# Expert stage: up products a tile ahead on four banks, a copy of W1 alone, row ids on VectorE

### What does this kernel compute?

```python
def _L0_ffn_ref(x, gate_w, gate_b, W1, b1, W2, b2):
    ...
    probs = jax.nn.softmax(xf @ gate_w + gate_b, axis=-1)
    top2_vals, top2_idx = jax.lax.top_k(probs, 2)
    cw = zeros((N, 8)).at[arange(N)[:, None], top2_idx].add(top2_vals)
    for w1, bb1, w2, bb2, we in experts:        # a scan in the reference
        h = gelu(xf @ w1 + bb1)                 # 128 -> 256
        acc = acc + we[:, None] * (h @ w2 + bb2)  # 256 -> 128
    ...
x = x + _L0_gnn_ref(_layernorm(x), adj, ...)
x = x + _L0_ffn_ref(_layernorm(x), ...)
```

### Which lines change?

Every tile's up products now run one tile ahead of its down products, on four banks (`UPS`); the down products keep two banks in place of four. VectorE copies only the 256 columns of W1. TensorE reads W2 and b2, ScalarE b1 and VectorE the row's weight at an address made from a register, so each of the three engines reads the packed word, which holds two tiles' pairs (`PAIR`) in place of four. VectorE loads two words per two tiles, one for the tiles that it combines and one for those that it stages. The row ids are made by one VectorE add, straight into the integer tile, between the two combines.

```diff
@@ -45,6 +45,8 @@
     TILES = (N + PAIRS * (P - 1)) // P
     TURN = 8
     WORD = 4
+    PAIR = 2
+    UPS = 4
     PREPARE = 4
     LEAD = 2
     FULL = (TILES - PREPARE) // TURN
@@ -290,6 +289,12 @@
             for j in range(TILES - FULL * TURN):
                 tile(FULL, j)
 
+
+        def load_experts(eng, k, j, lead):
+
+            word = k * (TURN // PAIR) + (j + lead + LEAD) // PAIR
+            both = eng.value_load(packed_i[0:1, bass.ds(word, 1)], min_val=0, max_val=2 ** (6 * PAIR) - 1)
+            return [[(both >> (6 * i + 3)) & 7, (both >> (6 * i)) & 7] for i in range(PAIR)]
 
         @block.sync
         def _(sp):
@@ -347,7 +352,7 @@
                     if a.after(TURN):
 
                         sp.wait_ge(combined, 2 * (a.n - TURN + 1))
-                        sp.wait_ge(ids_made, 2 * (a.n - TURN + 1))
+                        sp.wait_ge(ids_made, a.n - TURN + 1)
                         settle(sp)
                     sp.dma_start(XR[a.slot][:], rows_dram[bass.ds(value, P), :]).then_inc(row_in[a.slot], 16)
 
@@ -440,22 +445,12 @@
             def place(k, j):
 
                 a = Tile(k, j)
-                pool.wait_ge(row_in[a.slot], 16 * (a.turn + 1))
-                if a.after(TURN):
-                    pool.wait_ge(y_out[a.slot], 16 * a.turn)
-                settle(pool)
-                pool.tensor_tensor(number_of[:], XR[a.slot][:, ID:ID + 1], hide[:, bass.ds(a.n + LEAD, 1)],
-                                   ALU.add).then_inc(ids_made, 1)
-                pool.wait_ge(ids_made, 2 * a.n + 1)
-                settle(pool)
-                pool.tensor_copy(row_id[a.slot][:], number_of[:]).then_inc(ids_made, 1)
-                pool.wait_ge(ids_made, 2 * (a.n + 1))
+                pool.wait_ge(ids_made, a.n + 1)
                 pool.wait_ge(combined, 2 * (a.n + 1))
                 settle(pool)
                 pool.indirect_dma_start(out, bass.IndirectOffsetOnAxis(ap=row_id[a.slot][:], axis=0), Y[a.slot][:], None,
                                         bounds_check=N - 1, oob_is_err=False).then_inc(y_out[a.slot], 16)
 
-            pool.wait_ge(table_made, 2)
             turns(pool, place)
 
 
@@ -559,17 +554,16 @@
 
             act.activation(warm[:], minus_half[:, 0:1], ACT.Gelu)
 
-            def gelu(k, j, x_):
+            def gelu(k, j, x_, expert):
 
                 a = Tile(k, j)
-                u = a.unit(x_)
+                u, i4 = a.unit(x_), (2 * j + x_) % UPS
                 act.wait_ge(up_done, u + 1)
-                if a.after(1):
-                    act.wait_ge(down_done, u - 1)
-                act.wait_ge(staged, u + 1)
+                if a.after(UPS // 2):
+                    act.wait_ge(down_done, u - UPS + 1)
                 for i in range(FC):
-                    last = act.activation(gT[x_][:, i, :], up_ps[x_][:, i * P:(i + 1) * P], ACT.Gelu,
-                                          bias=WS[j % 4][x_][:, B1C + i:B1C + i + 1])
+                    last = act.activation(gT[i4][:, i, :], up_ps[i4][:, i * P:(i + 1) * P], ACT.Gelu,
+                                          bias=experts[:, bass.ds(expert, 1), B1C + i:B1C + i + 1].rearrange("p a n -> p (a n)"))
                 last.then_inc(gelu_made, 1)
 
             def take_xT(k, j):
@@ -582,13 +576,19 @@
                     act.wait_ge(up_done, 2 * (a.n - 3))
                 copy(XT[j % 4][:], xT_ps[j % 2][:, 0:P]).then_inc(xT_m, 1)
 
+            chosen = []
+
             def tile(k, j):
-                gelu(k, j, 0)
+                if j % PAIR == 0:
+                    chosen[:] = load_experts(act, k, j, 0)
+                both = chosen[j % PAIR]
+                gelu(k, j, 0, both[0])
                 take_xT(k, j + LEAD)
-                gelu(k, j, 1)
+                gelu(k, j, 1, both[1])
 
             for j in range(LEAD):
                 take_xT(0, j)
+            act.wait_ge(table_made, 1)
             turns(act, tile)
 
 
@@ -748,44 +748,50 @@
                 a = Tile(k, j)
                 if not a.real:
                     return
-                u = a.unit(x_)
+                u, i4 = a.unit(x_), (2 * j + x_) % UPS
                 if x_ == 0:
                     pe.wait_ge(xT_m, a.n + 1)
                 pe.wait_ge(staged, u + 1)
+                if a.after(UPS // 2):
+                    pe.wait_ge(gelu_made, u - UPS + 1)
+                for i in range(FC):
+                    last = mm(up_ps[i4][:, i * P:(i + 1) * P], WS[i4][:, i * P:(i + 1) * P], XT[j % 4][:], start=True, stop=True)
+                last.then_inc(up_done, 1)
+
+            def down(k, j, x_, expert):
+
+                a = Tile(k, j)
+                u, i4 = a.unit(x_), (2 * j + x_) % UPS
+                ps = down_ps[x_][:, 0:P]
                 if a.after(1):
-                    pe.wait_ge(gelu_made, u - 1)
-                for i in range(FC):
-                    last = mm(up_ps[x_][:, i * P:(i + 1) * P], WS[j % 4][x_][:, i * P:(i + 1) * P], XT[j % 4][:], start=True, stop=True)
-                last.then_inc(up_done, 1)
-
-            def down(k, j, x_):
-
-                a = Tile(k, j)
-                u = a.unit(x_)
-                ps = [down_ps[(2 * j + i) % 4][:, 0:P] for i in range(2)]
-                if x_ == 0:
-
-                    if a.after(2):
-                        pe.wait_ge(combined, a.unit(1) - 3)
-                    for i in range(2):
-                        mm(ps[i], ones[0:3, :], WS[j % 4][i][0:3, B2C:EXP].bitcast(bf16), start=True, stop=False)
+                    pe.wait_ge(combined, u - 1)
+                mm(ps, ones[0:3, :], experts[0:3, bass.ds(expert, 1), B2C:EXP].rearrange("p a n -> p (a n)").bitcast(bf16),
+                   start=True, stop=False)
                 pe.wait_ge(gelu_made, u + 1)
                 for i in range(FC):
-                    last = mm(ps[x_], gT[x_][:, i, :], WS[j % 4][x_][:, W2C + i * P:W2C + (i + 1) * P],
+                    last = mm(ps, gT[i4][:, i, :],
+                              experts[:, bass.ds(expert, 1), W2C + i * P:W2C + (i + 1) * P].rearrange("p a n -> p (a n)"),
                               start=False, stop=(i == FC - 1))
                 last.then_inc(down_done, 1)
 
+            chosen = []
+
             def tile(k, j):
-
-                turn_rows(k, j + LEAD)
-                up(k, j, 1)
-                down(k, j, 0)
+                if j % PAIR == 0:
+                    chosen[:] = load_experts(pe, k, j, 0)
+                both = chosen[j % PAIR]
+                turn_rows(k, j + LEAD + 1)
                 up(k, j + 1, 0)
-                down(k, j, 1)
-
-            for j in range(LEAD):
+                down(k, j, 0, both[0])
+                up(k, j + 1, 1)
+                down(k, j, 1, both[1])
+
+            for j in range(LEAD + 1):
                 turn_rows(0, j)
             up(0, 0, 0)
+            up(0, 0, 1)
+            pe.wait_ge(table_made, 1)
+            pe.wait_ge(b2_placed, 16 * 3 * E)
             turns(pe, tile)
 
 
@@ -1125,26 +1131,27 @@
             dve.tensor_copy(table_i[:], seven[0:2, 0:P]).then_inc(starts_made, 1)
             ts(hide[:], six[:, 0:P], number[:], -float(LEAD), ALU.subtract, ALU.add)
 
-            word = seven[0:1, 0:P].rearrange("r (k j) -> r k j", j=WORD)
-            pack = Chain(dve, c_pack, WORD)
+            word = seven[0:1, 0:P].rearrange("r (k j) -> r k j", j=PAIR)
+            pack = Chain(dve, c_pack, PAIR)
             pack.start(0)
-            pack.link(dve.tensor_copy(packed[:], word[:, :, WORD - 1]))
-            for j in range(WORD - 2, -1, -1):
+            pack.link(dve.tensor_copy(packed[:], word[:, :, PAIR - 1]))
+            for j in range(PAIR - 2, -1, -1):
                 pack.link(stt(packed[:], packed[:], float(E * E), word[:, :, j], ALU.mult, ALU.add))
             pack.end()
             dve.tensor_copy(packed_i[:], packed[:]).then_inc(table_made, 1)
             dve.wait_ge(table_made, 1)
             ts(hide[:], hide[:], 0.0, NOWHERE, ALU.is_gt, ALU.mult).then_inc(table_made, 1)
-            dve.wait_ge(table_made, 1)
-            dve.wait_ge(b2_placed, 16 * 3 * E)
+            dve.wait_ge(table_made, 2)
 
             def stage_expert(k, j, x_, expert):
 
                 a = Tile(k, j)
                 if not a.real:
                     return
-
-                dve.tensor_copy(WS[j % 4][x_][:], experts[:, bass.ds(expert, 1), :].rearrange("p a n -> p (a n)")).then_inc(staged, 1)
+                u, i4 = a.unit(x_), (2 * j + x_) % UPS
+                if a.after(UPS // 2):
+                    dve.wait_ge(up_done, u - UPS + 1)
+                dve.tensor_copy(WS[i4][:], experts[:, bass.ds(expert, 1), 0:F].rearrange("p a n -> p (a n)")).then_inc(staged, 1)
 
             def prepare(k, j):
 
@@ -1158,56 +1165,40 @@
                 ts(XN[j % 4][:], row[:, 0:P], row[:, MEAN:MEAN + 1], row[:, RS:RS + 1],
                    ALU.subtract, ALU.mult).then_inc(xn_m, 1)
 
-            def pick_weights(k, j, both):
-
```

(61 more changed lines are left out.)

### What did one profiled run look like?

The page is one execution under the profiler, slowest core; times in us unless marked ns, Lnnn a source line. Parts: engine busy times, 40 slices in busy tenths (PEclk is TensorE's granted clock), DMA queues, the critical chain, the costliest instruction groups (busy, mean ns, idle before and its releaser), DMA issues. The chain is left out here.

```text
span 612.1 us, 16144 instructions
## 1 busy us (share of the span) xinstructions
PE 473.5 (77%) x3407; PEld 377.7 (62%) x3430; DVE 429.6 (70%) x2285; ACT 344.2 (56%) x1210; POOL 332.3 (54%) x503
## 2 busy tenths in 40 slices
PE   2637879779787879877762169999999999999960
PEld 1425556557565557655542158898887877878850
DVE  4235566797889896799878757777776767767740
ACT  1428885676867766687750126666555555555530
POOL 5022543576566666567558515655555555655552
PEclk9969896895979885799995559999999999999995
DMA  8545000000000000000000112111112111111100
GB/s 190 137 137 164 2 2 1 21 20 19 15 5 19 19 19 19 5 15 20 21 19 29 38 48 54 43 43 41 49 49 55 51 45 54 51 43 45 43 7 0
DMA packets 30679, 25.36 MB, mean 41 GB/s; under 512 B 6767, under 2 KB 26489, under 8 KB 30640
## 3 DMA queue, kind: packets, MB, share of 16 engines
q1 hardware_dynamic: 25248, 15.99, 10.5%
q0 software_dynamic: 4960, 8.81, 4.4%
q10 hardware_dynamic: 432, 0.13, 0.1%
HBM read 14.03 MB, written 12.63 MB: 44 GB/s over the span
## 5 line engine op out<-in xcount | busy, mean ns | idle before, releaser
L571 ACT ACTIVATE gT<-bank,WS 128x128 f32<-128x128 f32 x364 | 114.0, 364 | 96.8 <-PE bank L758 86.8
L455 POOL DMA_INDIRECT out<-Y,row_id x91 | 96.4, 1060 | 91.3 <-DVE Y L1182 53.5
L774 PE MATMUL bank<-WS,gT 128*128 128x128 f32 x728 | 121.2, 290 | 0.0
L758 PE MATMUL bank<-XT,WS 128*128 128x128 f32 x728 | 117.1, 284 | 4.9 <-DVE WS L1147 3.0
L495 ACT ACTIVATE p<-z,nmax 128x128 f32<-128x128 f32 x256 | 99.1, 390 | 30.3 <-DVE nmax L864 30.1
L758 PEld LDWEIGHTS bank<-XT,WS 128*128 128x128 f32 x728 | 97.3, 194 | 12.2 <-DVE WS L1147 9.4
L774 PEld LDWEIGHTS bank<-WS,gT 128*128 128x128 f32 x728 | 96.2, 192 | 9.6 <-issue 0.2
L1147 DVE COPY WS<-experts 128x578 f32 x182 | 84.6, 466 | 15.3 <-issue 15.2
L426 POOL DMA_INDIRECT rows_by_pair<-R,slot_i x64 | 63.7, 995 | 40.4 <-DVE slot_i L1086 21.6
L649 PE MATMUL bank<-pT,h 128*32 128x128 f32 x512 | 83.0, 316 | 0.0
L864 DVE CUSTOM_DVE_ANT_0 z<-bank,w 128x128 f32<-128x128 f32 x256 | 59.1, 285 | 31.9 <-ACT w L480 31.5
(11 more groups left out here) (148 smaller groups left out, 839.6 us busy)
## 6 DMA issues: line engine op xcount, KB each, us to landing
XR<-rows_by_pair SPq DMA_DIRECT2D x91, 70.0 KB, 1.8
x_all<-in_x SPq DMA_DIRECT2D x16, 256.0 KB, 2.9
experts<-in_w SPq DMA_DIRECT2D x2, 1024.0 KB, 10.8
rows_by_pair<-pad SPq DMA_DIRECT2D x1, 1960.0 KB, 13.0
out<-Y,row_id POOLq DMA_INDIRECT x91, 2.3
adj_all<-in_adj SPq DMA_DIRECT2D x16, 64.0 KB, 2.5
rows_by_pair<-R,slot_i POOLq DMA_INDIRECT x64, 2.3
experts<-b_parts SPq DMA_DIRECT2D x24, 0.2 KB
```

The lines of the kernel that those rows point to most:

```text
L455: pool.indirect_dma_start(out, bass.IndirectOffsetOnAxis(ap=row_id[a.slot][:], axis=0), Y[a.slot][:], None, bounds_check=N - 1, oob_is_err ...
L571: last = act.activation(gT[x_][:, i, :], up_ps[x_][:, i * P:(i + 1) * P], ACT.Gelu, bias=WS[j % 4][x_][:, B1C + i:B1C + i + 1])
L758: last = mm(up_ps[x_][:, i * P:(i + 1) * P], WS[j % 4][x_][:, i * P:(i + 1) * P], XT[j % 4][:], start=True, stop=True)
L774: last = mm(ps[x_], gT[x_][:, i, :], WS[j % 4][x_][:, W2C + i * P:W2C + (i + 1) * P], start=False, stop=(i == FC - 1))
```

### What were the times without the change?

| Quantity | us |
|---|---|
| median of the runs | 603.6 |
| span of the profiled execution | 612.1 |
| PE, DVE, ACT, POOL busy in the span | 473.5, 429.6, 344.2, 332.3 |
| first transposition of the expert stage starts at | 357.86 |
| PE busy, 400 to 560 us (160 us) | 152.3 |
| DVE busy, 400 to 560 us | 113.4 |
| POOL busy, 400 to 560 us | 91.9 |
| wait of DVE for fetched rows, 365 to 600 us | 40.3 |
| mean weight load for a transposition, and for a bias product | 0.143, 0.092 |

### What was expected?

The prediction took GpSimd to bound the kernel where the change acts. From 603.6 us it took off 21 for the faster tiles and 9.6 for the shorter drain, giving 573 us, with a range of 556 to 590.

### Faster or slower?

Slower: a run takes 8.3% more time than it did.

The kernel with the change takes 652.5 us (median of four runs, 649.8 to 655.3) against 603.4 us before: a ratio of 1.083 with a 95% interval of 1.076 to 1.089. It is slower by 49 us.

What follows compares the result with a forecast made beforehand.

Steps and rivals of the forecast that it cites:

- GpSimd bound the stage, and that the ids should leave it: In the expert stage, GpSimd takes 2.48 us per tile; with the row ids on VectorE it needs about 1.90.
- The time from the last combine to the last scatter: At the end of the stage, this drain falls from 10.9 us to about 1.3, a gain of 9.6 us.
- VectorE's register reads cost 0.6 us per tile: On VectorE, register loads at 0.6 us each come four times as often, about 0.6 us per tile.
- VectorE's sum: On VectorE, about 1.75 us of work plus about 0.6 of register loads make 2.35 us per tile.
- the larger of two engines' sums: Over the stage's 91 tiles, VectorE's 2.35 us per tile replaces 2.58, a gain of 21 us.
- TensorE's tile costs about 2.1 us: On TensorE, four units 0.44 us apart, one transposition and two bias products, plus one register load per two tiles.
- the danger was in TensorE's own register reads: Reads and computed addresses stop TensorE's stream about 1.5 us per two tiles: 2.8 per tile, about 614 us; slower: chance 0.07.

### Why was the prediction wrong?

The forecast was 573 us, the kernel took 652.5. The main cause is that VectorE's register reads made the normalized rows late for TensorE: without these reads the kernel took 607.6 us.

**That GpSimd bound the stage, and that the ids should leave it: right.** GpSimd placed a tile in 2.48 us once nobody else worked, after the last combine, and SyncE waited 108.8 us for the ids. With the row ids alone moved to VectorE the kernel took 573.4 us (0.951 of before). The time from the last combine to the last scatter, 10.9 us, fell to 1.2 in the full change; 1.3 were forecast. That the rest of this gain of 31 us is in the changed kernel too, under a larger loss, is how the sum below reads it; no run put the ids back into the changed kernel. That the number of the forecast equals this run's is chance: it was reached with engine times that do not hold there.

The Trainium skill, page "Perfetto Trace Analysis", section "Identifying the Most-Contended Engine", would have the engine with the highest occupancy optimized first; it takes occupancy as a fair measure of how close GpSimd and VectorE are to their peak (roofline), and judges TensorE by its share of peak arithmetic and by the busy share of its weight loads. The trace does not agree: GpSimd was busy 91.9 of 160 us before (57%), VectorE 113.4 and TensorE's weight loads 130.9, and it was GpSimd's serial 2.48 us per tile, 0.90 of them counted as idle, that decided.

**That VectorE's register reads cost 0.6 us per tile of VectorE's time and no more: wrong, and this is the main cause.** Their size and number were about right: 93 reads after against 24 before, and 1.39 us from a tile's last combine to the copy behind two reads, once in two tiles, so 0.7 us per tile. VectorE's sum was about right too: 1.6 us busy per tile (20.2 of 40 us, at 3.15 us per tile) and 0.7 of reads, where 2.35 were forecast. The step that failed is to take the larger of two engines' sums (TensorE 2.1, VectorE 2.35 us) as the pace. Rows are normalized four tiles ahead and were transposed two ahead, now three, so one tile of slack is left where there were two. Once in two tiles the work goes from the end of a down product through VectorE for 3.3 us, the reads in its middle, before TensorE can transpose the next rows; TensorE has the products of one more tile to do meanwhile and then stands idle; between 365 and 640 us it waited 26.8 us for normalized rows. Without the reads on VectorE, always taking expert 0, the kernel took 607.6 us (one run): reads and computed addresses on VectorE cost 45 us. With every read in place but the rows normalized one tile earlier, it took 627.4 us: 25 us come back by the lead alone.

The Trainium skill, page "Advanced Engine Details and Errata", section "Sequencer Loop", says that other engine instructions can be read and queued while the sequencer's ucode executes. No run here shows an instruction queued from behind a read. What the trace shows is the instruction ahead: the chain has no separate time for the first of the two loads, which passed beside the combine. The copy behind the reads came 1.39 us after that combine.

**That TensorE's tile costs about 2.1 us: wrong by half a microsecond, the second cause.** The 0.44 us from one product to the next was taken for every step. The step from an up product onto a bias product is 0.64 us, already before the change, and with it a tile takes 2.30 us where TensorE never waits; and the change has two such steps per tile, because each bias product stands alone ahead of its down product. With the row ids moved and the bias products split, nothing else, the kernel took 603.2 us against 573.4, at 2.58 us per tile: 26 to 30 us, nearly the whole gain of the ids.

**That the danger was in TensorE's own register reads: wrong as to the size.** The risk named was 2.8 us per tile and 614 us from reads and computed addresses that stop TensorE's stream. Without any read on TensorE, its down products always at expert 0, the kernel took 658.0 us, no less than with them, because TensorE waits for VectorE either way. Where VectorE's reads are gone and TensorE's are left in, TensorE's tile takes 2.66 us, 0.08 more than with the bias products split alone.

The sum: 604.0 - 30.6 (ids) + 29.8 (bias products split) + 44.9 (VectorE's reads and addresses) = 648.1 of the 652.5 us measured. It joins three sets of runs, in which the kernel before took 603.4, 604.0 and 605.6 us, and one of its terms is a single run; worked out by the ratios to the kernel before, 7 us are left in place of 4.4. That remainder is all there is for TensorE's and ScalarE's reads, the rest of the computed addresses, the up products a tile ahead and the down products' two banks in place of four, and it isn't taken apart. The up products a tile ahead on four banks had no wait to remove: with the ids alone moved, TensorE was busy 40.00 of 40 us.

### What carries over to other kernels?

When a change moves a consumer earlier by a tile, move every producer that it waits for earlier by a tile too; otherwise an engine can wait for another that is busy half of the time, and no sum of busy times shows it. Here one tile more of lead on the normalized rows brought 652.5 us down to 627.4. When register reads are added, count what they delay behind them, not only what they take; another place for them in the order wasn't tried. Where a change has several parts, price TensorE's steps by the kind of step (product to product, product to bias) from the timeline, and try the part that relieves the limiting engine alone.

### What was not expected of the hardware?

- A 3x128 bf16 bias product starts 0.64 to 0.65 us after the 128x128 f32 products ahead of it, where another f32 product starts after 0.44, with fixed and with computed addresses alike. Two of them in a row take 0.22 us, one alone 0.15 to 0.16. Whether the type or the small contraction makes the step longer wasn't tried.
- Reading one word into a register and decoding two pairs took VectorE's sequencer about 0.31 + 0.19 us and small gaps; a pair of reads put 1.39 us between two VectorE instructions.
- A copy of 256 f32 columns took 310 ns against 467 for 578: 0.66 of the time for 0.44 of the columns.
